# Transposes and beta products placed between the wide products of two projections

### What does this kernel compute?

```python
k = x.reshape(Bs, Ts, Hn, d);  k = k / norm(k)
v = x @ W_write.T
beta = sigmoid(x @ W_beta.T)
v = v * beta;  k_beta = k * beta
...
A0 = tril(-(einsum('bhnid,bhnjd->bhnij', k_beta, k) * L), -1)
A = solve_triangular(eye - A0, eye, lower=True, unit_diagonal=True)
v = A @ v;  k_cumdecay = A @ (k_beta * decay_exp)
...
def step(S, inp):
    attn = tril(einsum('bhid,bhjd->bhij', k_i, k_i) * L)
    v_new = v_i - kcd_i @ S
    o_i = k_i * de @ S + attn @ v_new
    S_new = chunk_total_decay * S + einsum('bhcd,bhce->bhde', k_i * dw, v_new)
    return S_new, o_i
...
return out + o @ W_read.T
```

### What was edited?

The transposes of `o`, of `k` and of `Z` (after levels 0 and 1 of the inverse) and the beta products lose their places as runs of 4 to 16 and are issued one by one, one behind each product of `values` or `projection`. All products stay the same in number, operands and results. The output transposes of both tiles and the first four beta products now stand inside the second `values`, the `Z` transposes of level 0 inside the first, those of level 1 and the `k` transposes of the first tile inside the first `projection`, and the rest inside the second, but for four beta products behind it. ScalarE's evictions follow the new order.

```diff
@@ -1,3 +1,5 @@
+import functools
+
 import numpy as np
 from contextlib import ExitStack
 
@@ -552,12 +554,12 @@
                 for tile in inverse:
                     take_ZT(tile, 0)
                 each(prep[a], take_v)
-                each(scan[a], take_oT)
+                each(scan, take_oT)
                 each(prep[b], take_v)
-                each(scan[b], take_oT)
+                each(prep[a], take_kT)
                 for tile in inverse:
                     take_ZT(tile, 1)
-                each(prep, take_kT)
+                each(prep[b], take_kT)
                 each(prep, exp_beta)
                 each(scan, take_h2T)
 
@@ -871,39 +873,53 @@
                     last = nc.tensor.transpose(first[b][:, col(i)], h[:, b, col(i)], ident)
                 last.then_inc(hT_p, 1)
 
-            def transpose_k(tile):
-                n, b = no(tile), tile[1] % 2
-                pe.wait_ge(k_d, n + 1)
-                pe.wait_ge(v_d, n + 1)
-                for i in range(H):
-                    last = nc.tensor.transpose(first[b][:, col(i)], k[:, b, col(i)], ident)
-                last.then_inc(kT_p, 1)
-
-            def products(out, lhs, rhs, first, last):
+            def transpose_k(tile, i):
+                n, b = no(tile), tile[1] % 2
+                if i == 0:
+                    pe.wait_ge(k_d, n + 1)
+                    pe.wait_ge(v_d, n + 1)
+                last = nc.tensor.transpose(first[b][:, col(i)], k[:, b, col(i)], ident)
+                if i == H - 1:
+                    last.then_inc(kT_p, 1)
+
+            def products(out, lhs, rhs, first, last, between):
 
                 nc.tensor.matmul(out, lhs[0], rhs[0], start=first, stop=False)
+                between[0]()
                 nc.tensor.matmul(out, lhs[0], rhs[1], start=False, stop=False)
-                return nc.tensor.matmul(out, lhs[1], rhs[0], start=False, stop=last)
-
-            def values(tile):
+                between[1]()
+                op = nc.tensor.matmul(out, lhs[1], rhs[0], start=False, stop=last)
+                if last:
+                    return op
+                between[2]()
+                return op
+
+            def nothing():
+                pass
+
+            def spread(*small):
+
+                return list(small) + [nothing] * (3 * DC - len(small))
+
+            def values(tile, between):
                 n, b = no(tile), tile[1] % 2
                 pe.wait_ge(hT_d, n + 1)
                 if isinstance(n, int) and n == 0:
                     pe.wait_ge(w_split, 2)
                 for c in range(DC):
                     last = products(first[b][:, :], (hT_hi[:, b, col(c)], hT_lo[:, b, col(c)]), [w[:, c, :] for w in wwrite],
-                                    c == 0, c == DC - 1)
+                                    c == 0, c == DC - 1, between[3 * c:3 * c + 3])
                 last.then_inc(v_p, 1)
-
-            def beta_logits(tile):
-                n, b = no(tile), tile[1] % 2
-                need(pe, S_d, n - b - 3)
-                out = beta_b[:, 2 * H * b:2 * H * b + 2 * H]
-                for c in range(DC):
-
-                    nc.tensor.matmul(out, hT_hi[:, b, col(c)], wbeta[:, c, :], start=c == 0, stop=False)
-                    last = nc.tensor.matmul(out, hT_lo[:, b, col(c)], wbeta[:, c, :], start=False, stop=c == DC - 1)
-                last.then_inc(eb_p, 1)
+                between[3 * DC - 1]()
+
+            def beta_part(tile, i):
+                n, b = no(tile), tile[1] % 2
+                if i == 0:
+                    need(pe, S_d, n - b - 3)
+                last = nc.tensor.matmul(beta_b[:, 2 * H * b:2 * H * b + 2 * H], (hT_hi, hT_lo)[i % 2][:, b, col(i // 2)],
+                                        wbeta[:, i // 2, :], start=i == 0, stop=i == 2 * DC - 1)
+                if i == 2 * DC - 1:
+                    last.then_inc(eb_p, 1)
 
             def gram(tile):
                 n, b = no(tile), tile[1] % 2
@@ -940,12 +956,13 @@
                     last = nc.tensor.matmul(inv[b][:, col(i)], zuT[:, b, col(i)], rhs[:, col(i)], start=True, stop=True)
                 last.then_inc(H_p[l][j], 1)
 
-            def level_t(tile, l):
-                n, s = no(tile), tile[1]
-                pe.wait_ge(Z_d[l], n + 1)
-                for i in range(H):
-                    last = nc.tensor.transpose(inv[s % 2][:, col(i)], Z[:, s, col(i)], ident)
-                last.then_inc(T_p[l], 1)
+            def level_t(tile, l, i):
+                n, s = no(tile), tile[1]
+                if i == 0:
+                    pe.wait_ge(Z_d[l], n + 1)
+                last = nc.tensor.transpose(inv[s % 2][:, col(i)], Z[:, s, col(i)], ident)
+                if i == H - 1:
+                    last.then_inc(T_p[l], 1)
 
             def read_state(tile):
 
@@ -978,12 +995,13 @@
                     last = nc.tensor.matmul(stage[s % 2][:, col(i)], attnT[:, s, col(i)], vnew[:, s % 2, col(i)], start=True, stop=True)
                 last.then_inc(O_p, 1)
 
-            def transpose_o(tile):
-                n, b = no(tile), tile[1] % 2
-                pe.wait_ge(o_d, n + 1)
-                for i in range(H):
-                    last = nc.tensor.transpose(stage[b][:, col(i)], o[:, b, col(i)], ident)
-                last.then_inc(OT_p, 1)
+            def transpose_o(tile, i):
+                n, b = no(tile), tile[1] % 2
+                if i == 0:
+                    pe.wait_ge(o_d, n + 1)
+                last = nc.tensor.transpose(stage[b][:, col(i)], o[:, b, col(i)], ident)
+                if i == H - 1:
+                    last.then_inc(OT_p, 1)
 
             def state_update(tile):
                 n, s = no(tile), tile[1]
@@ -991,15 +1009,16 @@
                     last = nc.tensor.matmul(stage2[s % 2][:, col(i)], kdw[:, s, col(i)], vnew[:, s % 2, col(i)], start=True, stop=True)
                 last.then_inc(S_p, 1)
 
-            def projection(tile):
+            def projection(tile, between):
                 n, s = no(tile), tile[1]
                 pe.wait_ge(oT_d, n + 1)
                 if isinstance(n, int) and n == 0:
                     pe.wait_ge(w_split, 3)
                 for i in range(H):
                     last = products(stage[s % 2][:, :], (oT_hi[:, s % 2, col(i)], oT_lo[:, s % 2, col(i)]), [w[:, i, :] for w in wread],
-                                    i == 0, i == H - 1)
+                                    i == 0, i == H - 1, between[3 * i:3 * i + 3])
                 last.then_inc(OP_p, 1)
+                between[3 * H - 1]()
 
             def transpose_h2(tile):
                 n, s = no(tile), tile[1]
@@ -1045,10 +1064,26 @@
                     for tile in inverse:
                         product_h(tile, l, j)
 
-                def zt(l):
-                    for tile in inverse:
-                        level_t(tile, l)
-
+                def four(piece, pair):
+                    return [functools.partial(piece, tile, i) for tile in pair for i in range(H)]
+
+                def zt(pair, l):
+                    return [functools.partial(level_t, tile, l, i) for tile in pair for i in range(H)]
+
+                def beta(pair, lo, hi):
+                    return [functools.partial(beta_part, tile, i) for tile in pair for i in range(lo, hi)]
+
+                def each_spread(pair, product, small):
+
+                    if not pair:
+                        for piece in small:
+                            piece()
+                    for tile in pair:
+                        product(tile, spread(*small))
+
+                def padded(pieces, n=H):
+
+                    return pieces + [nothing] * (n - len(pieces))
 
                 a, b = slice(0, 1), slice(1, 2)
                 each(route, logits)
@@ -1063,23 +1098,21 @@
                 each(prep[b], transpose_h)
                 h(0, 2)
                 each(scan[b], corrected_values)
-                zt(0)
-                each(prep[a], values)
+                each_spread(prep[a], values, zt(inverse, 0))
                 zu(1)
                 each(scan[a], outputs, state_update)
                 h(1, 0)
                 each(scan[b], outputs, state_update)
-                each(scan[a], transpose_o)
                 h(1, 1)
-                each(prep[b], values)
-                each(scan[b], transpose_o)
+                each_spread(prep[b], values,
+                            padded(four(transpose_o, scan[a])) + padded(beta(prep[a], 0, 4)) + four(transpose_o, scan[b]))
                 h(1, 2)
-                each(scan[a], projection)
-                zt(1)
-                each(prep, transpose_k)
+                each_spread(scan[a], projection, padded(four(transpose_k, prep[a])) + zt(inverse, 1))
                 zu(2)
-                each(scan[b], projection)
-                each(prep, beta_logits)
+                each_spread(scan[b], projection,
```

(3 more changed lines are left out.)

### What did one profiled run look like?

How to read it: one execution, slowest core, us unless ns; L and a number is a source line. 1 busy time by engine, 2 the same in 40 slices (tenths; PEclk the granted TensorE clock), 3 DMA queues, 4 the chain that set the end, 5 groups by cost and what they waited for, 6 DMA issues and landing times.

```text
span 5824.6 us, 137298 instructions
## 1 busy us (share of the span) xinstructions
PE 5600.2 (96%) x34948; PEld 5200.9 (89%) x34949; DVE 2554.7 (44%) x5543; ACT 1839.7 (32%) x3614; POOL 3173.7 (54%) x2320
## 2 busy tenths in 40 slices
PE   8999999999996799999999999999999999999998
PEld 7888888888885799999999999999999999999998
DVE  6888888888887222222222222222222222222222
ACT  3222222222221333333333333333333333333333
POOL 4566556565655455455555555555555555555554
PEclk9999999999998899999999999999999999999999
DMA  2001010101000454555455555545555555454554
GB/s 79 31 27 33 22 33 22 33 22 33 27 29 23 126 108 106 120 106 121 106 122 109 118 110 116 112 106 119 109 114 114 111 117 108 104 122 105 122 110 101
DMA packets 258543, 503.60 MB, mean 86 GB/s; under 512 B 118434, under 2 KB 118691, under 8 KB 249700
## 3 DMA queue, kind: packets, MB, share of 16 engines
q0 software_dynamic: 138640, 287.15, 26.5%
q1 hardware_dynamic: 119764, 214.95, 11.1%
HBM read 320.47 MB, written 181.48 MB: 86 GB/s over the span
## 4 chain that ended last, share of the span: by engine, by line
PE 67%; issue 0%; DMA 0%; ACT 0%; DVE 0%; ACTq 0%; SPq 0%; POOL 0%; POOLq 0%
PE bank L1501 20%; PE bank L1503 20%; PE bank L1502 20%; PE bank L1495 4%; PE bank L1522 3%; DMA slot_b<-slots 0%; DMA xg<-h_rows,slot_b 0%; ACTq L1434 0%; POOL out L1392 0%; DVE xlo L1309 0%; ACT xhi L1448 0%; ACT y L1464 0%; SPq L1264 0%; ACTq L1433 0%; DVE hlo L1319 0%
## 5 line engine op out<-in xcount | busy, mean ns | idle before, releaser
L1501 PE MATMUL bank<-whi,xhi 128*128 x4352 | 1515.1, 348 | 10.4 <-issue 6.0
L1502 PE MATMUL bank<-wlo,xhi 128*128 x4352 | 1467.2, 337 | 0.0
L1503 PE MATMUL bank<-whi,xlo 128*128 x4352 | 1467.1, 337 | 0.0
L1392 POOL DMA_INDIRECT out<-y,slot_b x544 | 866.0, 1592 | 926.3 <-DMA out<-y,slot_b 632.0
L1385 POOL DMA_INDIRECT xg<-h_rows,slot_b x549 | 546.1, 995 | 859.5 <-DMA slot_b<-slots 446.2
L1314 DVE TENSOR_TENSOR hm<-sg,bank 128x384 f32<-128x384 f32 x544 | 301.4, 554 | 1619.5 <-ACT sg L1453 1619.5
L1319 DVE TENSOR_TENSOR hlo<-bank,hhi 128x384 fp32r<-128x384 f32 x544 | 303.3, 558 | 1295.8 <-ACT hhi L1458 1295.8
L1501 PEld LDWEIGHTS bank<-whi,xhi 128*128 128x128 f32 x4352 | 817.3, 188 | 31.6 <-issue 23.0
L1502 PEld LDWEIGHTS bank<-wlo,xhi 128*128 128x128 f32 x4352 | 818.2, 188 | 0.0
L1503 PEld LDWEIGHTS bank<-whi,xlo 128*128 128x128 f32 x4352 | 816.7, 188 | 0.0
L1299 POOL TENSOR_TENSOR wlo<-raw,whi 128x3072 f32 (+1 forms) x128 | 697.1, 5446 | 55.2 <-ACT whi L1427 39.1
(11 more groups left out here) (203 smaller groups left out, 8239.9 us busy)
## 6 DMA issues: line engine op xcount, KB each, us to landing
raw<-in_w_experts SPq DMA_DIRECT2D x66, 2304.0 KB, 9.7
x<-in_x SPq DMA_DIRECT2D x66, 256.0 KB, 2.7
out<-x SPq DMA_DIRECT2D x64, 256.0 KB, 3.1
h_rows<-h SPq DMA_DIRECT2D x64, 256.0 KB, 3.3
slot_b<-slots SPq DMA_DIRECT2D x549, 1.0 KB, 1.7
xg<-h_rows,slot_b POOLq DMA_INDIRECT x549, 3.8
out<-y,slot_b POOLq DMA_INDIRECT x544, 4.8
slots<-pay,posi POOLq DMA_INDIRECT x512, 2.1
```

The source lines that it names most:

```text
L1392: pool.indirect_dma_start(out_d, bass.IndirectOffsetOnAxis(ap=slot_b[:, j, 0:1], axis=0), y[:, j % 4, :], None, compute_op=ALU.add).then_i ...
L1501: nc.tensor.matmul(out, hi, w_hi[:, bass.ds(at, width)], start=start, stop=False)
L1502: nc.tensor.matmul(out, hi, w_lo[:, bass.ds(at, width)], start=False, stop=False)
L1503: return nc.tensor.matmul(out, lo, w_hi[:, bass.ds(at, width)], start=False, stop=stop)
```

### How long did it take before?

| | before |
|---|---|
| time, median of 3 runs | 5828.95 us (5827.17 to 5830.74) |
| span of the profiled execution | 5824.6 us |
| attention stage, about | the first 1800 us |
| from 1000 to 1300 us: TensorE busy | 280.48 of 300 us |
| the same stretch: VectorE, ScalarE, GpSimd busy | 253.17, 68.38, 176.70 us |
| the same stretch: granted TensorE clock | 0.97 of full speed |
| from 200 to 1650 us: TensorE waits for VectorE's `left` | 39.5 us, 28 times |
| the same: for VectorE's `Z` (first step of the inverse) | 29.8 us, 22 times |
| the same: for VectorE's `zuT` | 10.4 us, 14 times |

### Did it help?

About level: a run takes 0.38% more time than it did.

The kernel with the change takes 5850.41 us (median of 5 runs, 5846.48 to 5858.37) against 5830.23 us for the kernel before on the same chip (5827.17 to 5832.38): 20.2 us more, a ratio of 1.0038 with a 95% interval of 1.0026 to 1.0051 (the ratio is estimated from all the runs, so it isn't quite that of the two medians). The profiled execution has a span of 5847.6 us against 5824.6 us, at nearly the same granted clock (0.986 and 0.985).

The account below looks back on a forecast made before the run. The prediction took TensorE as busiest, VectorE close behind and late in each slot awaited by TensorE. Delays of 1.0 and 0.4 us, less a little saved overhead, net +0.6 us over some 32 slots: +19 us, 5848 us, range 5785 to 5876.

Parts of the forecast that it names:

- No gain from the order of the products: TensorE, attention stage: 0.23 us per wide product and 0.11 us per small one in either order; nothing from interleaving itself.
- two loads fitted under one wide product: TensorE, between wide products: small one's load vanishes, costing about 0.055 us; time 5772 us; faster by over 0.2%: chance 0.24.
- The first read projection's result comes 1.3 us later after its start: First read projection: twelve small instructions inside delay its result 12 x 0.11 = 1.3 us; VectorE passes on about 1.0 us.
- The runs of small instructions moved ahead cancel (+0.45 and -0.45 us): TensorE, each slot: the runs moved ahead add 0.45 us and take 0.45 us away.
- ScalarE's eviction of the second `Z` transpose: Behind the first read projection: the second transpose ends only with it, so its eviction may show for 0.4 us.
- A little overhead saved at the changes between kinds of product: TensorE, each slot: a little overhead saved at changes between product kinds, set against the delays; no size given.
- VectorE is packed behind the result and passes the delay on in every slot, +0.6 us net: VectorE, packed until the subtraction TensorE waits for, passes on about 1.0 us; all terms net +0.6 us a slot.
- 19 forecast: Whole kernel: +0.6 us a slot over some 32 slots, so +19 us; slower by over 0.2%: chance 0.52.

### Why was the prediction right in its time, and where a step of it missed?

The main cause of the 20.2 us: small instructions between the wide products of a projection don't become cheaper there, but they push the projection's end back by what they cost, and VectorE, which works on a packed list, waits for that end and hands the delay on. With the interleaving in the first `projection` of a slot alone (the first read projection), and everything else as before, the kernel took 5854.66 us against 5830.02, as much as the whole change; with the interleaving in the first `values` alone (the first write projection), for whose end nobody waits, it took 5831.26 us against 5828.77, which can't be told from no change. A slot is one turn of the attention pipeline. Of the 31 that were cut out of the trace, the usual ones last 55.3 us before the change and four short ones 53.4 us; every second one is long, about 60 us, for a wait and a dip of the granted clock.

Point by point:

- **No gain from the order of the products** (the prediction: a wide product costs 0.23 us and a small one 0.11 us, in either order). Right. A pair of them costs 0.35 us after the change. The small ones are bound by one weight load per instruction: products of 8 columns come every 0.11 us, as do 128-column transposes. Had two loads fitted under one wide product (2 x 0.11 us is less than its 0.23), the pair would have cost less than 0.35 us; it didn't, so the sum over the list stays. The Trainium skill, "TensorE: Matmul & The Clock Gate", section "LDWEIGHTS (loading the stationary operand)", gives a load in ns as its columns / 1.2. For 128 columns that comes to an estimate of 107 ns, and the 0.11 us of the trace agrees.
- **The first read projection's result comes 1.3 us later after its start, for twelve small instructions inside, and VectorE passes on about 1.0 us of it.** Right in kind: VectorE waits 0.87 us for the result where it waited for nothing, and takes it 1.44 us later in a usual slot, 1.3 us in a short one. The other 0.5 us come from a step that the prediction had at zero, the next.
- **The runs of small instructions moved ahead cancel (+0.45 and -0.45 us).** This missed. They cancel only behind the first read projection, where the next products start at 12.25 us of the slot and not 12.12. On the way there the Horner products of the inverse behind the second write projection come about 0.5 us late, and so does the start of the first read projection, at 8.03 us and not 7.50. VectorE waits for those Horner products too: up to 2.1 us at a time where it was 1.2. With both read projections whole and only the write projections interleaved the kernel still took 5838.03 us against 5828.77, 9.3 us more; with the first write projection alone it was 2.5 us more, within noise, so most of the 9.3 us belongs to the second write projection and to the changed order of the small instructions, which that kernel keeps.
- **ScalarE's eviction of the second `Z` transpose, behind the first read projection, shows for 0.4 us.** Missed in size. It ends at 1027.89 us, and the product that reads it is due at about 1027.98 us; the 16 products there take 2.01 us in all where they took 1.95.
- **A little overhead saved at the changes between kinds of product.** Missed. The prediction gives no number, but its sum of 1.0 and 0.4 us comes to +0.6 only with 0.8 us a slot saved here, and no row stands for that. Nothing was saved: from the start of the first read projection to the product behind the second and the beta products, TensorE took 10.92 us before and 10.57 us after, with four small instructions fewer, which are worth 0.45 us.
- **VectorE is packed behind the result and passes the delay on in every slot, +0.6 us net.** This is the step that failed in its form, though its sum held. The stage grew by 19.1 us in 31 slots, 0.6 us on average, but hardly a slot shows that: usual slots (55.3 us) grow by 0.2 us and four short ones (53.4 us) by 3.3 us each. VectorE was not only packed; in the usual slots one of its small operations, a conversion of indices, took 2.4 us and ended only with GpSimd's two `kdw` operations (128x512 each), and a hold-up whose end hardly moves swallows a delay ahead of it. In the short slots VectorE ran free, and the delay pushed it into that hold-up. The trace of before showed this (the conversion had a mean of 1.14 us where it takes 0.17 us alone) and the prediction didn't read it.
- **The time.** That 20.2 us were measured and 19 forecast is then largely luck: the delay was 1.4 us and not 1.0, the eviction and the saved overhead were near zero and not +0.4 and -0.8, the hold-up took most of the delay in most slots and more than doubled it in four, and 3.3 us of the traced stage's growth are one slot in which the granted clock was 0.94 against 1.00.
- **A wrong turn after the result.** The collision in the short slots makes 13.3 us of the loss in the trace, and it looked like the cause. It isn't: with `kdw` moved behind GpSimd's next operation in both kernels, the changed one took 5873.36 us and its partner 5834.79 us. The loss went from 20 to 39 us, since now slots that had swallowed the delay felt all of its 1.46 us.
- **Undoing one part doesn't give back its share.** With the first read projection whole again the kernel took 5845.81 us, only about 5 us less than the whole change, though this part alone costs 24.6 us: the second write projection still makes VectorE 0.5 us late, and then it waits 1.17 us for the second read projection's result.

What stays open: how the 9 to 16 us of the partial kernels divide to the microsecond. Those with a read projection issued whole keep the changed order of the small instructions behind it and of ScalarE's evictions, and what that order costs wasn't measured by itself. The long slots, with their dips of the granted clock (below), differ by up to 3 us and more between kernels, which is as much as several of the effects told here.

### What carries over to other kernels?

Before interleaving small products with wide ones on TensorE, compare three prices in the trace: a wide one in a run, a small one in a run, and the time between two small ones of very few columns; if the last equals the small one's, it isn't the columns that set it, and here no order hid it. Then ask who waits for the end of each wide chain: filling it delays its result by the whole of the filling, which is harmless only where nobody waits (here 8 transposes in the first write projection, no change; 12 small ones in the first read projection, 24.6 us). When a delay passes through an engine that is held up by another one, look for the end of that hold-up first: it can swallow the delay in one repetition (+0.2 us for 1.4 us here) and more than double it in another (+3.3 us for 1.3 us), so look at every repetition and not at the mean.

### What did the runs show of the hardware that wasn't expected?

A conversion of 128x8 values on VectorE took 0.17 us, or 2.4 to 2.5 us while GpSimd ran first a 128x1 and then two 128x512 operations (2.7 us at most). A hold-up can also be cut in two: in the usual slots of the changed kernel, where VectorE came in the middle of `kdw`, one scalar operation took 0.61 us and the conversion 0.74 us, each ending within 0.05 us of one of GpSimd's two operations.

TensorE's granted clock fell to half inside the long slots, after a stretch in which it had little to do. The slot of before that starts at 544.09 us, in stretches of 4 us:

```profile
544.09:604.37 60.28, 55.56 (x414) 51.96 (x414) 49.15 (x122) 13.43 (x40) 32.73 (x34) 0.94 0.08 27
576.00:580.00 4.00, 1.21 (x8) 0.95 (x8) 3.48 (x5) 1.19 (x2) 2.86 (x2) 0.82 0.01 2
580.00:584.00 4.00, 4.00 (x19) 3.69 (x18) 2.55 (x6) 1.91 (x8) 0.00 (x0) 0.50 0.00 0
584.00:588.00 4.00, 4.00 (x32) 4.00 (x31) 2.38 (x6) 0.45 (x4) 0.00 (x0) 0.82 0.00 0
588.00:592.00 4.00, 3.92 (x35) 3.73 (x35) 3.71 (x9) 2.86 (x14) 0.10 (x1) 1.00 0.01 2
```

TensorE was busy for 1.21 of 4 us, in its wait for the first step of the inverse; then the clock was 0.50, its 1.2 GHz level, for the next 4 us, in which it issued 19 products where 32 to 35 fit in the later stretches. This slot is 60.3 us long, a usual one without the dip 55.3 us: 5 us between two slots of one kernel, where the change moved a usual slot by 0.2 us. What part of the 5 us is the wait and what part the clock wasn't taken apart.
